# Heads of attention from two fp32r parts in row halves of the array, maxima of 1024 columns, a ring of half scores, and stacks staged by SP and copied by GpSimd

## The chip, the cores and the metric

One core of a Trainium2 chip runs the whole kernel. Its engines run side by side and wait for one another through semaphores: TensorE (products), VectorE, ScalarE, GpSimd (called Pool in the code) and SyncE (SP), which here issues nearly all DMAs. The metric is the device time of one execution in microseconds (us); lower is better.

## The reference, cut to what matters

Four transformer layers, each with its own attention, work on x of shape 2 x 1024 x 256 (two batches, 1024 tokens, 256 channels). Layers 1 and 3 have softmax attention with 16 heads of 16 channels; they are what the change touches. For each of the 2 x 16 heads it is

```
scores = scale * q @ k.T            # 1024 x 1024, over 16 channels
probs  = softmax(scores)            # over the keys; layer 3 adds a mask
head   = probs @ v                  # 1024 x 16
```

with q, k and v linear in the normalized x; layer 3 turns q and k by rotary tables first. An output projection, a residual sum and (layer 3) an MLP of 1024 channels follow. Layer 0 has linear attention over the heads, layer 2 one head of 256 channels; both are as they were. The scores feed an exponential, so they are wanted nearly exact in float32.

## The kernel before, in words

Every engine has its own program, written out by hand in the order in which it runs: `pe_*` for TensorE, `act_*` for ScalarE, `dve_*` for VectorE, `pool_*` for GpSimd and `sp_*` for SP. Nothing is scheduled by a planner. A semaphore counts up with each result; `at(name, stage, value)` gives the count for which a reader waits. So an instruction that waits holds all that stands behind it on its engine.

A headed layer `L` ("l1" or "l3") has two stages. In the first (`pe_qkv`, `act_qkv`, `dve_qkv`, `pool_qkv`) the tokens come in 4 chunks of 512, and 16 pieces (q or k, 128 channels, 512 tokens) leave PSUM. Each piece is split into three bf16 parts, whose sum is the float32 number to about its last bits: ScalarE writes part 0 and part 1, VectorE and GpSimd subtract (lines L876, L906, L879, L912). In layer 3 VectorE turns the piece first (L892, L895, L900). SP writes the parts to the DRAM tensor `PQK` (`sp_parts`).

In the second stage 32 heads run (`NH`), each of 8 tiles (`TT`) of 128 rows. For a head SP builds a stack of q and one of k in SBUF from `PQK` (`stack`): six products of parts (Q_PARTS against K_PARTS), 96 rows of 1024 bf16 columns, plus rows for the mask and the row maxima. Four slots (`LDS`) hold stacks. For a tile TensorE does four things:

- the maxima products, queries against all keys, in two halves of 512 columns, into banks 4 and 5 (`max_tile`, L1024). They run 12 tiles ahead of the scores. VectorE takes the maximum of each half (L1124) and the smaller of the two negated ones for a head (L1128).
- the score products, keys against queries, two halves into two neighbouring banks (`scores`, L1043). The row maximum enters as two rows of the q stack, so what leaves is score minus maximum.
- one exponential by ScalarE over both banks, 1024 columns (L1109), into `PT`.
- the value products in float32, four at once in column tiles of 32 (`values`, L1055); the column of ones in `Vc` gives the softmax sum. They come one tile behind the scores.

The maxima of head e+1 go round while head e runs: GpSimd splits them into two bf16 parts (L1143, L1146), TensorE turns them (`max_turn`, after tile 5, L1033), ScalarE copies them (L1095), and a DMA of SP puts them straight into the q stack (`max_row`, L1192). TensorE waits for that at the first scores of the head. SP's order for a head is: stack of head e+3, values of e+1, output store of e-1, row of e+1. GpSimd has nothing else in the heads but to split some weights in the last four (L415, L418). The heads are loops of four heads each on every engine.

## Time and profile before

| | |
|---|---|
| median of 3 runs | 1576.48 us (1575.05 to 1578.32) |
| span of the profiled execution | 1568.8 us; its own time beside the span is not listed |
| TensorE, VectorE, ScalarE, GpSimd busy | 92%, 74%, 53%, 21% of the span |
| DMA engines busy (queue q1) | 15.7% of 16 engines |
| granted TensorE clock, mean | 0.961 of 2.4 GHz |
| heads of layer 1 and layer 3 | from about 205 us to 605 us, and from 1040 us to 1449 us |

The span runs from the first to the last instruction. Busy shares are means over the whole span; stages differ, so what bounds a stage has to be read in that stage. A matmul's end is modelled, and matmuls overlap, so the distance between starts tells more than the length. L12 is line 12 of the kernel. SPq is SP's queue of DMA issues.

### The profile page before, as it was taken

The numbers are of one execution on the slowest core, as the hardware profiler recorded it, in microseconds if no ns is written. First come the engines' busy times: TensorE is split into PE (matmuls) and PEld (weight loads), VectorE is DVE, ScalarE is ACT, GpSimd is POOL, SyncE is SP. The second block draws the span as 40 slices with busy tenths as digits, with TensorE's granted clock in tenths as the row PEclk, the third lists the DMA queues.
The fourth block names the chain that finished last, engine by engine and source line by source line (L and its number), as shares of the span: only waits on it lengthen the run. The fifth ranks groups of instructions, "written<-read, shape, count | busy, mean of one in ns | idle before, by whom it ended". The sixth has DMA issues, their size and how long they took to land.

```text
span 1568.8 us, 28175 instructions
## 1 busy us (share of the span) xinstructions
PE 1439.3 (92%) x9496; PEld 780.6 (50%) x9496; DVE 1158.4 (74%) x1952; ACT 833.0 (53%) x1089; POOL 331.2 (21%) x360
## 2 busy tenths in 40 slices
PE   6978699999999997688987998889999999999798
PEld 5867423333333333565655897623333333334598
DVE  6668688888888888736553558988888888886432
ACT  3336446666666665232333723336666666666552
POOL 3545600000000013521225424500000000023320
PEclk9899879999999999899998999969999999999999
DMA  6001431111111121200000002311111111121101
GB/s 249 3 1 41 149 112 48 48 49 48 48 47 45 46 66 60 77 0 1 1 0 27 1 1 95 108 65 51 48 48 46 46 46 46 49 60 54 61 14 41
DMA packets 65499, 80.20 MB, mean 51 GB/s; under 512 B 6743, under 2 KB 47449, under 8 KB 65053
## 3 DMA queue, kind: packets, MB, share of 16 engines
q1 hardware_dynamic: 64716, 78.54, 15.7%
q8 instruction: 39, 0.64, 0.2%
q10 hardware_dynamic: 720, 0.83, 0.2%
q14 instruction: 24, 0.19, 0.0%
HBM read 51.50 MB, written 23.40 MB: 48 GB/s over the span
## 4 chain that ended last, share of the span: by engine, by line
PE 76%; DVE 14%; DMA 3%; issue 3%; POOL 2%; ACT 2%; SPq 1%; DVEq 0%; ACTq 0%
PE PS L1055 19%; PE PS L1024 18%; PE PS L1043 14%; PE PS L403 6%; PE PS L405 6%; PE PS L404 6%; PE PS L1394 2%; PE PS L402 2%; DVE xh L334 2%; DVE stats L295 1%; DVE arena L906 1%; DVE nmx L1124 1%; PE PS L529 1%; PE PS L1436 1%; DMA aux<-rd 1%
## 5 line engine op out<-in xcount | busy, mean ns | idle before, releaser
L1124 DVE TENSOR_REDUCE nmx<-PS 128x1 f32<-128x512 f32 x1024 | 685.0, 691 | 110.1 <-PE PS L1024 106.5
L1109 ACT ACTIVATE arena<-PS 128x1024 f32<-128x1024 f32 x512 | 524.3, 1024 | 274.1 <-PE PS L1043 272.7
L1024 PE MATMUL PS<-arena 97*128 97x512 bf16 x1024 | 405.3, 397 | 18.0 <-DVE nmx L1124 13.0
L1055 PE MATMUL PS<-arena,Vc 128*32 128x256 f32 x4096 | 344.9, 409 | 0.9 <-ACT arena L1109 0.9
L1043 PE MATMUL PS<-arena 99*128 99x512 bf16 x1024 | 308.7, 382 | 0.0
L1024 PEld LDWEIGHTS PS<-arena 97*128 97x128 bf16 x1024 | 98.6, 96 | 281.5 <-issue 117.6
L1055 PEld LDWEIGHTS PS<-arena,Vc 128*32 128x32 f32 x4096 | 112.8, 149 | 220.0 <-issue 208.3
L1143 POOL TENSOR_TENSOR msplit<-mx,zeros 128x8 bf16<-128x8 f32 x64 | 14.6, 228 | 762.8 <-DVE mx L1128 762.8
L1043 PEld LDWEIGHTS PS<-arena 99*128 99x128 bf16 x1024 | 99.9, 99 | 67.8 <-issue 10.4
L374 ACT ACTIVATE hT<-PS,ab 128x512 f32<-128x512 f32 x56 | 43.3, 780 | 98.7 <-PE PS L357 98.7
L382 POOL TENSOR_TENSOR hT_r<-hT,hT_r 128x512 fp32r<-128x512 f32 x48 | 65.2, 1366 | 117.0 <-ACT hT_r L374 116.2
L405 PE MATMUL PS<-split_r,arena_r 128*128 128x256 f32 (+1 forms) x288 | 84.9, 295 | 0.0
L1625 DVE TENSOR_TENSOR arena_r<-arena,arena_r 128x512 fp32r<-128x512 f32 x64 | 56.6, 915 | 34.2 <-ACT arena_r L1615 34.2
L460 DVE TENSOR_TENSOR X<-PS,X 128x512 f32<-128x512 f32 x40 | 27.0, 686 | 72.4 <-PE PS L405 66.0
L357 PE MATMUL PS<-ident,xh 128*128 128x128 f32 x224 | 34.0, 297 | 43.0 <-DVE xh L331 20.0
L403 PE MATMUL PS<-split_r,arena_r 128*128 128x256 f32 x256 | 72.5, 283 | 0.0
L404 PE MATMUL PS<-wM_r,arena_r 128*128 128x256 f32 x256 | 72.4, 283 | 0.0
L1615 ACT ACTIVATE arena<-PS,cols 128x512 f32<-128x512 f32 x64 | 45.1, 705 | 50.9 <-PE PS L405 47.3
L403 PE MATMUL PS<-hT_r,work_r 128*128 128x512 f32 x128 | 51.7, 404 | 7.6 <-POOL hT_r L382 6.8
L1394 PE MATMUL PS<-arena 128*128 128x512 f32 x128 | 57.5, 593 | 0.9 <-DVE arena L1519 0.9
L405 PEld LDWEIGHTS PS<-split_r,arena_r 128*128 128x128 f32 x288 | 55.1, 191 | 1.3
L906 DVE TENSOR_TENSOR arena<-arena,split 128x512 f32<-128x512 f32 x32 | 40.5, 1274 | 16.6 <-ACT split L876 14.5
(183 smaller groups left out, 2051.9 us busy)
## 6 DMA issues: line engine op xcount, KB each, us to landing
pqk<-split SPq DMA_DIRECT2D x32, 384.0 KB, 2.9
arena<-pqk SPq DMA_DIRECT2D x128, 96.0 KB
arena<-pqk SPq DMA_DIRECT2D x128, 64.0 KB
od<-OE SPq DMA_DIRECT2D x64, 128.0 KB
arena<-pqk SPq DMA_DIRECT2D x128, 32.0 KB
Vc<-arena SPq DMA_DIRECT2D x64, 64.0 KB, 3.8
aux<-od SPq DMA_DIRECT2D x16, 256.0 KB
aux<-rd SPq DMA_DIRECT2D x16, 256.0 KB
```

Of the source, the lines that this page charges most:

```text
L382: nc.gpsimd.tensor_tensor(hT_r[:, c % 2, 1, m, :], hT[:, c % 2, 1, m, :], hT_r[:, c % 2, 0, m, :].bitcast(F32), ALU.subtract).then_inc(S[" ...
L403: nc.tensor.matmul(out, lhs[0], rhs[0], start=start, stop=False)
L404: nc.tensor.matmul(out, lhs[0], rhs[1], start=False, stop=False)
L405: return nc.tensor.matmul(out, lhs[1], rhs[0], start=False, stop=stop)
L906: nc.vector.tensor_tensor(rest[:, i % 4, :], qk_f32[:, i % 4, :], parts[:, i % 4, 0, :], ALU.subtract).then_inc(S["r1"], 1)
L1024: nc.tensor.matmul(bank(4 + half), QS[0:MAX_ROWS, s, t * P:(t + 1) * P], KS[0:MAX_ROWS, s, half * CW:(half + 1) * CW], start=True, stop=Tr ...
L1043: last = nc.tensor.matmul(bank(2 * (t % 2) + half), KS[0:EXP_ROWS, s, t * P:(t + 1) * P], QS[0:EXP_ROWS, s, half * CW:(half + 1) * CW], st ...
L1055: last = nc.tensor.matmul(PS[32 * j:32 * j + 32, 6 + e % 2, 0:256], Vc[:, e % 2, :, t], PT[:, t % 4, 256 * j:256 * j + 256], start=(t == 0 ...
L1109: nc.scalar.activation(PT[:, t % 4, :], bank2(2 * (t % 2)), ACT.Exp, scale=HEADS[L]["scale"]).then_inc(S["exp"], 1)
L1124: nc.vector.tensor_reduce(nmx[:, e % 4, r:r + 1], bank(4 + r % 2), AX.X, ALU.max, negate=True).then_inc(S["max_used"], 1)
L1394: last = nc.tensor.matmul(bank(2 * (n % 2) + half), QT2[:, k, n * P:(n + 1) * P], KT2[:, k, b * T + half * CW:b * T + (half + 1) * CW], st ...
L1625: nc.vector.tensor_tensor(G_r[:, c % 2, 1, f, :], G[:, c % 2, 1, f, :], G_r[:, c % 2, 0, f, :].bitcast(F32), ALU.subtract).then_inc(S["gel ...
```

## The change

- **Two parts for three.** A piece is split into two fp32r parts, high and low. ScalarE writes the high part (in layer 1 both copies come straight from PSUM), GpSimd subtracts; VectorE has no part in the split any more. A stack holds three products (high x high, high x low, low x high): 48 rows instead of 96, of 4 bytes instead of 2. `PQK` stores each part as often as the stack needs it, so a stack is 48 whole rows of 4 KB. Three DMAs write a piece.
- **Row halves.** Each stack lies twice in its slot: rows 0 to 48 for the maxima products, rows 64 to 114 for the score products, which have the maxima's two rows and a row of ones besides. A maxima product and a score product take turns, half by half.
- **Maxima of 1024 columns.** The halves go to two neighbouring banks (4 and 5, or 6 and 7), and one reduction takes both. The step that joined two halves is gone. The maxima products run 14 tiles ahead.
- **Ring of half scores.** Banks 0 to 2 are a ring of three halves; one exponential takes 512 columns. The turned maxima pass through the ring too. Bank 3 holds the head's output, alone. The value products of two tiles come together, after every second tile.
- **Stacks staged.** SP loads a head's stacks into one staging tile each for q and k (`Qst`, `Kst`), four DMAs of 48 rows. GpSimd copies them into the slot (`copy_stack`). SP may load the next stack only when both copies are done. The turned maxima go the same way: a DMA to `mstage`, then a copy by GpSimd (`max_row`). The turn comes after tile 3 (`TURN`) instead of 5.
- The loops over heads are written out. `dve_heads_out` for the first batch comes inside VectorE's heads.

The core of the diff:

```diff
-PARTS = 3
-Q_PARTS = (0, 0, 0, 1, 1, 2)
-K_PARTS = (0, 1, 2, 0, 1, 0)
-ROW_MASK = HD * len(Q_PARTS)
-ROW_MAX = ROW_MASK + 1
-MAX_ROWS = ROW_MASK + 1
-EXP_ROWS = ROW_MASK + 3
+PARTS = 2
+STACK = 3
+GROUP = 64
+SUM_ROWS = HD * STACK
+MAX_ROWS = SUM_ROWS + 1
+ROWS_AT = 3
+EXP_ROWS = SUM_ROWS + ROWS_AT
+ROWS_USED = GROUP + EXP_ROWS
 LDS = 4
+RING = 3
+LEAD = 14
+TURN = 3
...
+        PQK = nc.dram_tensor("pqk", (2, NH, STACK, HD, T), F32, kind="Internal").ap()
...
+        def act_split(act, L, i):
+            if HEADS[L]["rope"]:
+                act.wait_ge(*at("rot", L, i + 1))
+                nc.scalar.copy(pieces_r[:, i % 4, 0, :], pieces[:, i % 4, 1, :]).then_inc(S["qk_high"], 1)
+                return
+            col = HEADS[L]["col"] + i % (2 * CC)
+            act.wait_ge(*at("qkp", L, i + 1))
+            piece_free(act, L, i)
+            nc.scalar.activation(pieces[:, i % 4, 1, :], bank(4 + 2 * (i % 2)), ACT.Identity,
+                                 bias=cols[:, col:col + 1])
+            nc.scalar.activation(pieces_r[:, i % 4, 0, :], bank(4 + 2 * (i % 2)), ACT.Identity,
+                                 bias=cols[:, col:col + 1]).then_inc(S["qk_used"], 1)
...
+        def copy_stack(pool, L, e):
+            s = e % LDS
+            pool.wait_ge(*at("staged", L, 16 * STAGED[L] * (e + 1)))
+            if e >= LDS:
+                pool.wait_ge(*at("ring_full", L, RING_AT[TT * (e - LDS) + TT - 1, 1] + 1))
+            nc.gpsimd.tensor_copy(QS_r[0:ROWS_USED, s, :], Qst[0:ROWS_USED, :]).then_inc(S["stack"], 1)
+            nc.gpsimd.tensor_copy(KS_r[0:ROWS_USED, s, :], Kst[0:ROWS_USED, :]).then_inc(S["stack"], 1)
...
+            def ring_bank(item):
+
+                if item >= RING:
+                    pe.wait_ge(*at("ring_used", L, item - RING + 1))
+                return item % RING
...
+            def max_half(g, half):
+                e, t = g // TT, g % TT
                 s = e % LDS
-                if t == 0 and half == 0:
-                    pe.wait_ge(*at(f"stack_{s}", L, v4(it, e, 16 * HEADS[L]["loads"])))
-                r = 2 * t + half
-                if it is not None or 16 * e + r >= 2:
-                    pe.wait_ge(*at("max_used", L, v(it, 16, e, r - 1)))
-                nc.tensor.matmul(bank(4 + half), QS[0:MAX_ROWS, s, t * P:(t + 1) * P],
-                                 KS[0:MAX_ROWS, s, half * CW:(half + 1) * CW],
-                                 start=True, stop=True).then_inc(S["max_scores"], 1)
-
-            def max_turn(it, e):
-
-                pe.wait_ge(*at("max_split", L, v(it, 1, e, 1)))
-                if it is not None or e >= 2:
-                    pe.wait_ge(*at("out_used", L, v(it, 1, e, -1)))
-                nc.tensor.transpose(PS[:, 6 + e % 2, 256:320].bitcast(BF16)[0:16, 0:P], msplit[:, e % 4, :],
-                                    identb[:, :]).then_inc(S["max_turned"], 1)
-
-            def scores(it, e, t):
+                last = nc.tensor.matmul(bank(4 + 2 * (g % 2) + half), QS_r[0:MAX_ROWS, s, t * P:(t + 1) * P],
+                                        KS_r[0:MAX_ROWS, s, half * CW:(half + 1) * CW], start=True, stop=True)
+                if half:
+                    last.then_inc(S["max_scores"], 1)
...
+            def score_half(u, half, b):
+                e, t = u // TT, u % TT
                 s = e % LDS
+                rows_ = slice(GROUP, GROUP + EXP_ROWS)
+                nc.tensor.matmul(bank(b), KS_r[rows_, s, t * P:(t + 1) * P],
+                                 QS_r[rows_, s, half * CW:(half + 1) * CW],
+                                 start=True, stop=True).then_inc(S["ring_full"], 1)
...
+            for u in range(TILES):
+                e, t = u // TT, u % TT
+                g = u + LEAD
+                if e == NH - 2 and t == TT - 2:
+                    pe.wait_ge(*at("max_used", L, TILES))
+                    pe_heads_out(pe, L, 0)
                 if t == 0:
+                    pe.wait_ge(*at("max_row", L, e + 1))
+                if g < TILES:
+                    max_ready(g)
                 for half in range(2):
+                    b = ring_bank(RING_AT[u, half])
+                    if g < TILES:
+                        max_half(g, half)
+                    score_half(u, half, b)
+                if t == TURN and e + 1 < NH:
+                    turn(e + 1)
+                if u and u % 2 == 0:
+                    values(u - 2)
+                    values(u - 1)
+            values(TILES - 2)
+            values(TILES - 1)
...
+            for g in range(TILES):
+                dve.wait_ge(*at("max_scores", L, g + 1))
+                nc.vector.tensor_reduce(nmx[:, g // TT % 4, g % TT:g % TT + 1], bank2(4 + 2 * (g % 2)), AX.X, ALU.max,
+                                        negate=True).then_inc(S["max_used"], 1)
...
+            def split_max(e):
+                pool.wait_ge(*at("max_used", L, TT * (e + 1)))
+                if e >= 2:
+                    pool.wait_ge(*at("ring_full", L, RING_AT["turn", e - 2] + 1))
+                nc.gpsimd.tensor_tensor(msplit_r[:, e % 2, 0:8], nmx[:, e % 4, :], zeros8[:, :],
                                         ALU.add).then_inc(S["max_hi"], 1)
+                pool.wait_ge(*at("max_hi", L, e + 1))
+                nc.gpsimd.tensor_tensor(msplit_r[:, e % 2, 8:16], nmx[:, e % 4, :], msplit_r[:, e % 2, 0:8].bitcast(F32),
                                         ALU.subtract).then_inc(S["max_split"], 1)
 
+            def max_row(e):
+                pool.wait_ge(*at("stack", L, 2 * min(NH, e + 3)))
+                pool.wait_ge(*at("max_staged", L, 16 * (e + 1)))
+                nc.gpsimd.tensor_copy(QS_r[GROUP:GROUP + ROWS_AT, e % LDS, :], mstage[GROUP:GROUP + ROWS_AT, :]
+                                      ).then_inc(S["max_row"], 1)
+                pool.wait_ge(*at("max_row", L, e + 1))
+            split_max(0)
+            max_row(0)
+            for e in range(NH):
+                if e + 3 < NH:
+                    copy_stack(pool, L, e + 3)
+                if e + 1 < NH:
+                    split_max(e + 1)
+                    max_row(e + 1)
+                if e == NH - 4:
+                    pool.wait_ge(*loaded)
+                if 0 <= e - (NH - 4) < len(weights):
+                    split_weights(pool, *weights[e - (NH - 4)])
...
+            def stack(e):
+                if e:
+                    sp.wait_ge(*at("stack", L, 2 * e))
+                if e % H == 0:
+                    b = e // H
+                    row = MD[b * H:b * H + 1, :] if L == "l3" else ins["zeros"]
+                    sp.dma_start(Kst[SUM_ROWS:GROUP + 1:GROUP - SUM_ROWS, :], row.to_broadcast([2, T])
+                                 ).then_inc(S["mask_row"], 16)
+                    sp.wait_ge(*at("mask_row", L, 16 * (b + 1)))
+                for qk, dst in ((0, Qst), (1, Kst)):
+                    for g in (0, GROUP + ROWS_AT):
+                        sp.dma_start(dst[g:g + SUM_ROWS, :], PQK[qk, e].rearrange("s d t -> (s d) t")
+                                     ).then_inc(S["staged"], 16)
+            def max_row(e):
+                sp.wait_ge(*at("ring_used", L, RING_AT["turn", e] + 1))
+                if e:
+                    sp.wait_ge(*at("max_row", L, e))
+                sp.dma_start(mstage[GROUP + 1:GROUP + ROWS_AT, :].rearrange("p (t c) -> p t c", t=TT),
+                             mrow[:, e % 4, :]).then_inc(S["max_staged"], 16)
...
```

TensorE in the middle of the heads. Before, from one tile's value products over a tile with its two maxima products (L1024), two score products (L1043) and four value products (L1055) to the next:

```order
L1055 MATMUL PS<-arena,Vc 32x256 x4
L1023 REGISTER_ALU
L1024 MATMUL PS<-arena 128x512
L1043 MATMUL PS<-arena 128x512 x2
L1023 REGISTER_ALU
L1024 MATMUL PS<-arena 128x512
L1049 REGISTER_ALU
L1055 MATMUL PS<-arena,Vc 32x256 x4
```

In the changed kernel the same place has maxima products at L1011, score products at L1020, value products at L1037 and the turn at L1027:

```order
L1037 MATMUL PS<-arena,Vc 32x256 x8
L1011 MATMUL PS<-arena_r 128x512
L1020 MATMUL PS<-arena_r 128x512
L1011 MATMUL PS<-arena_r 128x512
L1020 MATMUL PS<-arena_r 128x512
L1027 MATMUL PS<-ident,msplit 16x128
L1011 MATMUL PS<-arena_r 128x512
L1020 MATMUL PS<-arena_r 128x512
L1011 MATMUL PS<-arena_r 128x512
L1020 MATMUL PS<-arena_r 128x512
L1037 MATMUL PS<-arena,Vc 32x256 x8
```

The two kinds of 128x512 products now alternate one by one, and the eight value products of two tiles stand together.

GpSimd in the heads, before (the split of one head's maxima, twice):

```order
L1143 TENSOR_TENSOR msplit<-mx,zeros 128x8
L1146 TENSOR_TENSOR msplit<-mx,msplit 128x8
L1142 REGISTER_ALU
L1143 TENSOR_TENSOR msplit<-mx,zeros 128x8
L1146 TENSOR_TENSOR msplit<-mx,msplit 128x8
```

and in the changed kernel, for one head and the start of the next (L921 and L922 copy the staged stacks `work`, L1132 the staged row `xh`):

```order
L921 CAST arena_r<-work 115x1024
L922 CAST arena_r<-work 115x1024
L1122 TENSOR_TENSOR msplit<-nmx,zeros 128x8
L1125 TENSOR_TENSOR msplit<-nmx,msplit 128x8
L1132 CAST arena_r<-xh 3x1024
L921 CAST arena_r<-work 115x1024
L922 CAST arena_r<-work 115x1024
```

Three copies of 1024 columns per head stand on GpSimd where nothing stood, and the stack copies of a head come behind the row copy of the head before.

SP in the heads, before, one head (L1173 stack, L1181 values, L1187 output, L1192 maxima):

```order
L1173 DMA arena<-pqk 48x1x1024
L1173 ISA
L1173 DMA arena<-pqk 32x1x1024
L1173 ISA
L1173 DMA arena<-pqk 16x1024
L1173 ISA
L1173 DMA arena<-pqk 48x1x1024
L1173 DMA arena<-pqk 32x1x1024
L1173 DMA arena<-pqk 16x1024
L1181 ISA
L1181 DMA Vc<-arena 128x128
```

and in the changed kernel, one head (L1162 stack, L1175 values, L1179 output, L1169 maxima) and the next stack:

```order
L1162 DMA work<-pqk 48x1024 x4
L1175 DMA Vc<-arena 128x128
L1179 DMA od<-OE 4x32x256
L1169 DMA xh<-mrow 2x8x128
L1162 DMA work<-pqk 48x1024 x4
```

The order of the four kinds is kept; a stack has four DMAs instead of six, of twice the bytes in all, and goes to the staging tile.

## Rows read from the trace of the kernel before

**Rows 1.** The page, busy time, share and instructions of each engine

```profile
PE 1439.3 (92%) x9496; PEld 780.6 (50%) x9496; DVE 1158.4 (74%) x1952; ACT 833.0 (53%) x1089; POOL 331.2 (21%) x360
```

**Rows 2.** Windows: us, busy and (x) instructions per engine, clock, DMA share, GB/s

```profile
300.00:400.00 100.00, 100.00 (x770) 34.25 (x767) 86.12 (x135) 68.14 (x80) 3.19 (x16) 1.00 0.15 47
960.00:1022.00 62.00, 53.01 (x281) 44.25 (x279) 61.48 (x80) 24.40 (x39) 31.79 (x22) 0.99 0.30 100
1022.00:1040.00 18.00, 13.81 (x25) 2.56 (x26) 16.94 (x28) 2.15 (x3) 2.43 (x4) 0.50 0.23 77
...
1443.00:1447.00 4.00, 4.00 (x38) 1.19 (x38) 0.00 (x0) 3.54 (x4) 0.00 (x0) 1.00 0.11 33
```

**Rows 3.** The page's costliest groups: line, operation, count, busy us, mean ns, idle before

```profile
L1124 DVE TENSOR_REDUCE nmx<-PS 128x1 f32<-128x512 f32 x1024 | 685.0, 691 | 110.1 <-PE PS L1024 106.5
L1109 ACT ACTIVATE arena<-PS 128x1024 f32<-128x1024 f32 x512 | 524.3, 1024 | 274.1 <-PE PS L1043 272.7
```

**Rows 4.** Timeline of one tile in layer 1's heads: start us, length us, engine

```profile
401.17 0.39 PE L1024 MATMUL PS<-arena 97*128 97x512 bf16 x1
...
401.39 0.60 PE L1043 MATMUL PS<-arena 99*128 99x512 bf16 x2
401.60 1.34 DVE L1124 TENSOR_REDUCE nmx<-PS 128x1 f32<-128x512 f32 x2 [0.23 <-PE PS L1024]
...
401.83 0.38 PE L1024 MATMUL PS<-arena 97*128 97x512 bf16 x1
...
402.14 0.67 PE L1055 MATMUL PS<-arena,Vc 128*32 128x256 f32 x8
...
402.75 0.39 PE L1024 MATMUL PS<-arena 97*128 97x512 bf16 x1
```

**Rows 5.** Timeline of layer 3's heads: first maxima row, first scores, last values

```profile
1037.08 0.74 SPq L1192 DMA_DIRECT2D arena<-mrow  x1
...
1039.94 1.06 PE L1043 MATMUL PS<-arena 99*128 99x512 bf16 x2
...
1448.75 0.67 PE L1055 MATMUL PS<-arena,Vc 128*32 128x256 f32 x8 [0.47 <-ACT arena L1109]
```

**Rows 6.** Timeline of layer 2's MLP, TensorE: first and last of six fp32r products

```profile
898.53 0.39 PE L404 MATMUL PS<-hT_r,work_r 128*128 128x512 f32 x1
...
899.67 0.39 PE L403 MATMUL PS<-hT_r,work_r 128*128 128x512 f32 x1
```

**Rows 7.** Groups by shape, VectorE

```profile
L906 DVE TENSOR_TENSOR arena<-arena,split 128x512 f32<-128x512 f32 x32 | 40.5, 1274 | 16.6 <-ACT split L876 14.5 <-POOL split L912 2.1
...
L1529 DVE TENSOR_REDUCE nm<-PS 128x1 f32<-128x1024 f32 x16 | 19.5, 1220 | 11.6 <-PE PS L1394 11.6
...
L948 DVE MEMSET arena<- 3x4096 f32 x2 | 6.9, 3472 | 1.8 <-issue 1.8
```

**Rows 8.** Timeline of layer 2, ScalarE: two neighbouring copies from PSUM

```profile
737.62 0.58 ACT L1458 COPY aux<-PS 128x512 f32<-128x512 f32 x1 [5.83 <-PE PS L405]
738.10 0.59 ACT L1495 COPY arena<-PS 128x512 f32<-128x512 f32 x1
```

**Rows 9.** Timeline of layer 3's last heads, GpSimd: a cast of weights

```profile
1389.22 1.04 POOL L415 CAST work_r<-wM 128x1024 fp32r<-128x1024 f32 x1
```

**Rows 10.** Timeline of SP's issues for one head in layer 1

```profile
410.10 4.49 SPq L1173 DMA_DIRECT2D arena<-pqk  x6
414.76 0.58 SPq L1181 DMA_DIRECT2D Vc<-arena  x1
415.52 0.66 SPq L1187 DMA_DIRECT2D od<-OE  x1
```

**Rows 11.** DMA in 210 to 580 us (queue: packets, MB, share; issues: KB, us to landing)

```profile
q1 hardware_dynamic: 16801, 19.01, 17.0%
...
Vc<-arena SPq DMA_DIRECT2D x30, 64.0 KB, 3.9
...
arena<-od SPq DMA_DIRECT2D x1, 64.0 KB, 2.4
```

476 lines of the change are left out of this document (190 added, 286 removed).

## Prediction

> **What bounds the kernel now.** The page's busy shares (92% for TensorE) [rows 1] are an average over stages, so I read the stages next. In the middle of the heads TensorE is busy for all of 100 us at full clock, VectorE for 86.1, ScalarE for 68.1, and the DMA engines for 15% [rows 2]; the costliest groups are the half-tile maxima on VectorE (1024 x 0.691 us) and the exponentials (512 x 1.024 us) [rows 3]. The timeline of one tile gives TensorE's cycle: maxima product at 401.17, two score products from 401.39, second maxima product at 401.83, value products at 402.14, next tile at 402.75 [rows 4]. So a tile costs 1.58 us: products 0.22 each, 0.09 for going over to the value products' 32-column tiles (0.31 - 0.22), and 0.61 for the values with the way back. 770 TensorE instructions in 100 us [rows 2], 12 a tile and one turn in 8 tiles, give the same 1.575. VectorE's two reductions take 1.34 of it and wait. A head is 12.6 us, TensorE bound. The heads of layer 3 last from 1039.94 to 1449.4, 409.5 us [rows 5]: 32 x 12.6 and 6.3 more (output projection of the first batch, start at half clock). Layer 1 has the same pace. Ahead of the heads of layer 3 VectorE is the bound, busy 61.5 of 62 us, TensorE 53.0 [rows 2].
>
> **TensorE after.** The maxima product uses rows 0 to 48 of the array, the score product rows 64 to 114, issued alternately. Six fp32r products of 512 columns in a row start 0.228 us apart, weight loads included [rows 6]; so the type costs 0.01 each. If the halves run at once, two tiles cost 4 x 0.227 = 0.91, one switch 0.09, and the values at most 2 x 0.61: 2.22, or 8.9 a head, with the turn 9.2. If they run one after the other, 8 x 0.227 + 0.09 + 1.22 = 3.13 at most, and 2.95 if only one of two ways back is paid: with the turn 12.1 to 12.8 a head. No row of before shows two row halves; the value products, 8 instructions of 256 columns on four column tiles in 0.67 us [rows 4] where one product of 512 columns is counted 0.39, show that column tiles overlap. I take "at once". By the Trainium skill (TensorE: Matmul & The Clock Gate, measured speedup vs the span model) four row tiles gave 3.07 times the throughput, not 4; by that a pair would take 0.30 and a head 9.8, still below the period found next, and the serial case would be the unlikely one.
>
> **VectorE after.** One reduction of 1024 columns per tile. The 1024-column reduction of layer 2 takes 1.220 us [rows 7]; two neighbours of 0.691 fill 1.34 [rows 4], so neighbours overlap by 0.02 to 0.04: 1.20 a tile, 9.6 a head.
>
> **ScalarE after.** Two exponentials of 512 columns. Copies of 512 from PSUM last 0.58 but start 0.48 apart [rows 8]; so 16 x 0.48 and two smaller copies, at most 8.6 a head. By whole durations it would be 10.2, as much as the loop below. Three banks of ring are enough to feed it: the first group of values waits only for the tile two back, so at most one group (0.61) and one product (0.39 to land) stand between a freed bank and its next score, against two filled banks, 0.96.
>
> **The loop through GpSimd and SP.** This is what I think sets the pace. Per head: (1) GpSimd copies two stacks, 115 x 1024: a cast of 1024 columns in the heads takes 1.04 [rows 9], with the gap 1.12, twice 2.24; (2) only then SP may issue the next stack into the same staging tiles, four DMAs of 192 KB: six such issues took 4.49 now, 0.75 each with register work, 0.70 without: 2.8; (3) SP then issues the values load and the output store, 0.58 and 0.66 with gaps, 1.3 [rows 10]; (4) only behind these stands the maxima's row. Its landing: in the idle start of layer 3 it was issued at 1037.08 and the score products that wait for it began at 1039.94, with TensorE busy until then: at most 2.86 [rows 5]; the quickest landing of a DMA in the heads is 2.4, that of the values load 3.9 [rows 11]. I take 2.6. (5) GpSimd copies the row, 3 x 1024, again 1.12, and only then turns to the next head's stacks. Sum 2.24 + 2.8 + 1.3 + 2.6 + 1.12 + 0.1 for semaphores = 10.2; with the handover to TensorE **10.3 a head**. The turn is ready in time: TensorE gives it after tile 3 (about 5 us into the head), ScalarE copies it by 5.9, SP comes to it at 6.4. GpSimd's own work, 3.4 + 0.5, leaves it idle 6 us a head. By the Trainium skill (DMA: Bandwidth & Descriptors, anatomy of one DMA) a DMA costs 2.0 us and its bytes at 436 GB/s; with 2.0 the loop is 9.7 and VectorE would bound, 38 us less than my sum. No landing of [rows 11] is below 2.4.
>
> **Traffic.** A head now reads 786 KB for stacks where it read 384, with 192 for values and output: 980 KB. In the heads 19.01 MB kept 16 engines busy 17.0% of 370 us [rows 11]: 302 GB/s while busy, so 3.2 us a head, less than the 4.1 in which it is issued. The row finds the queues nearly empty.
>
> **Ahead of the heads.** VectorE loses 16 subtractions of 1.274 and a memset of 3.47 per layer [rows 7]. In layer 3, where it bounds, 23.8 us come off, but TensorE's 53 of 62 us allow 9 (bounds 0 and 16). In layer 1 VectorE isn't the bound; the memset's 3.5 is given back, since GpSimd gets six copies and SP three issues per piece instead of one, and the last stack, a row of ones and the maxima's row come one after another: net +3 over both layers. The lead is 14 reductions of 1.20 for 12 x 1.34, nothing. Together -6.
>
> **Sum.** Heads: 64 x (12.6 - 10.3) = 147. 1568.8 - 147 - 6 = 1416 of span. The profiled execution's time beside its span isn't given; the median of the runs is 7.7 above the span, and I add that: **1423 us**.
>
> **Rivals.** (a) VectorE sets the pace: the row lands in 2.0 or SP issues faster. 9.6 a head: 45 less, 1378. For it: the terms of the loop are rounded up; against: each was measured. It is the low bound. At the high end the row lands like the values load, 3.9: 11.6 a head, 83 more, 1506, or 1515 with nothing gained ahead of the heads. (b) The change doesn't do what it says: the halves run one after the other. 12.4 a head, 13 less than now, 1557. For it: each fp32r product brings its weight load, and no row shows a row tile. (c) Slower: the stacks clog the queues. Their rows go to 48 partitions at a time, 4 KB each; if such rows move at 40% of 302 GB/s, a head's 980 KB take 8.1 us from 2.3 on, the row issued behind them lands near 12.8, and with its copy the head lasts 13.9: 64 x 1.3 = 83 more, 1654. It decides from a landing of 4.9 us on (12.6 a head). For it: the staging tile is single, so nothing hides a late transfer; against: the mean in [rows 11] holds 2 KB rows to few partitions already. (d) TensorE waits about a fifth of its time and the granted clock falls: in 1022 to 1040 it was 0.50 (the 1.2 GHz level) with 25 products in 18 us, and it takes 44% of the heads at that level to lose all that is won. Against: between 1443 and 1447, with no maxima products, it stayed at 1.00 [rows 2], and the tile after is denser than that lead.
>
> **How the numbers follow.** The forecast with its bounds, 1375 to 1515: 0.74; below 1375 0.04. (b) 0.10, of which 0.08 faster by a little (0.05 below 1535, where the halves overlap in part), 0.02 slower. (c) 0.06. (d) 0.03. A loss and a gain that cancel 0.03. The forecast's bounds leave out 0.26; reaching into (b), to **1375 to 1535**, they leave out about 0.20. Faster by over 0.2% (about what a measurement of this kernel can tell) 0.86, within it 0.03, slower 0.11.
>
> **What would show it.** Right: an unbroken score product starting within 0.05 us of each maxima product; reductions of about 1.22 us; head period 10.2 to 10.4, with TensorE's longest wait at a head's first tile, for GpSimd's row copy; GpSimd's stack copies 1.04; the row's DMA issued about 6.4 us after the first stack copy. Wrong: no such wait and a period of 9.6 (a); score products 0.22 behind the maxima products and a period above 12 (b); the row's DMA landing after more than 4.9 us (c); a granted clock below 0.9 in the heads (d); or ScalarE without gaps, its exponentials 0.59 apart.

## The result and the profile after

The changed kernel takes **1558.6 us** (median of 4 runs, 1556.8 to 1566.2); the kernel before, run beside it, 1575.8. The ratio is 0.9895 with a 95% interval of 0.9871 to 0.9918: faster by 17 us where 153 were forecast, and outside the range. Medians here are over all runs of a kernel; ratios and their intervals leave out a slow run, of which runs 8 and 12 below have one each.

The page after: busy time by engine, then (line, operation, count, busy us, mean ns, idle before) the groups that answer to [rows 1] and [rows 3].

```profile
span 1554.9 us, 24780 instructions
PE 1326.2 (85%) x9496; PEld 849.4 (55%) x9496; DVE 1034.5 (67%) x1341; ACT 828.2 (53%) x1569; POOL 524.9 (34%) x552
...
L1110 DVE TENSOR_REDUCE nmx<-PS 128x1 f32<-128x1024 f32 x512 | 608.9, 1220 | 163.1 <-PE PS L1011 162.8
L1099 ACT ACTIVATE arena<-PS 128x512 f32<-128x512 f32 x1024 | 544.6, 604 | 231.7 <-PE PS L1020 227.9
L1011 PE MATMUL PS<-arena_r 49*128 49x512 f32 x1024 | 413.3, 482 | 112.7 <-POOL arena_r L1132 46.9
L1020 PE MATMUL PS<-arena_r 51*128 51x512 f32 x1024 | 405.3, 473 | 2.7 <-ACT arena L1099 2.7
```

TensorE fell from 1439 to 1326 us of busy time, and of the 113 only 17 reached the end. No engine is full any more: the time went into waiting. The timeline shows where (layer 1; a pair of tiles from 398.87 and the start of the next at 401.53; start, length, engine; to be read against [rows 4]):

```profile
398.87 0.49 PE L1011 MATMUL PS<-arena_r 49*128 49x512 f32 x1
398.87 0.50 PE L1020 MATMUL PS<-arena_r 51*128 51x512 f32 x1
399.20 0.39 PE L1011 MATMUL PS<-arena_r 49*128 49x512 f32 x1
399.21 0.39 PE L1020 MATMUL PS<-arena_r 51*128 51x512 f32 x1
399.41 2.07 ACT L1099 ACTIVATE arena<-PS 128x512 f32<-128x512 f32 x4 [0.77 <-PE PS L1020]
399.44 0.39 PE L1011 MATMUL PS<-arena_r 49*128 49x512 f32 x1
399.44 0.39 PE L1020 MATMUL PS<-arena_r 51*128 51x512 f32 x1
399.63 2.35 DVE L1110 TENSOR_REDUCE nmx<-PS 128x1 f32<-128x1024 f32 x2 [0.47 <-PE PS L1011]
400.06 0.50 PE L1011 MATMUL PS<-arena_r 49*128 49x512 f32 x1 [0.22 <-ACT arena L1099]
400.06 0.50 PE L1020 MATMUL PS<-arena_r 51*128 51x512 f32 x1
400.49 1.10 PE L1037 MATMUL PS<-arena,Vc 128*32 128x256 f32 x16
401.20 1.03 POOL L1132 CAST arena_r<-xh 3x1024 fp32r<-3x1024 f32 x1 [5.57 <-DMA xh<-mrow]
401.53 0.50 PE L1011 MATMUL PS<-arena_r 49*128 49x512 f32 x1
```

The row halves do run at once: each score product (L1020) starts within 0.01 us of its maxima product (L1011). The fourth pair of products waits: it could follow the third after 0.34 and comes after 0.62 (399.44 to 400.06), put down to ScalarE's exponentials. They are fed late in turn, with 0.77 idle ahead of four in 2.07. A usual pair is 2.65 (401.53 less 398.87 is 2.66), and the pair with the turn 3.14 (from 395.73 to 398.87): 3 x 2.65 + 3.14 = 11.1 us a head. I read the heads' lengths off the starts of GpSimd's row copies: in layer 1, 31 of them make 367.9 us and in layer 3 362.8. At 11.1 they would be 344.1; the other 42.5 are mostly in heads of 12 to 22 us, eight in each layer. The longest, 21.1 and 22.0, stand where the first batch ends. SyncE there (issues):

```profile
415.59 1.71 SPq L1162 DMA_DIRECT2D work<-pqk  x4
417.34 0.53 SPq L1175 DMA_DIRECT2D Vc<-arena  x1
417.92 0.56 SPq L1179 DMA_DIRECT2D od<-OE  x1
423.06 0.60 SPq L1184 DMA_DIRECT2D Rs<-od  x1
423.71 2.48 SPq L1263 DMA_DIRECT2D aux<-od  x4
426.29 0.69 SPq L1169 DMA_DIRECT2D xh<-mrow  x1
```

It issues the last store of the batch at 417.92, waits 5 us for it, reads the sums, loads 1 MB of outputs, and only then sends the row (426.29), which lands late as well; in the other heads the row is issued 1.8 us after the store. GpSimd's copy of it:

```profile
433.18 1.03 POOL L1132 CAST arena_r<-xh 3x1024 fp32r<-3x1024 f32 x1 [15.35 <-DMA xh<-mrow]
```

Ahead of the heads the time grew. First scores and last value products of layer 1 before (for layer 3 before see [rows 5]: 1039.94 and 1448.75):

```profile
205.13 1.06 PE L1043 MATMUL PS<-arena 99*128 99x512 bf16 x2
...
615.94 0.67 PE L1055 MATMUL PS<-arena,Vc 128*32 128x256 f32 x8 [0.47 <-ACT arena L1109]
```

and after, of layers 1 and 3:

```profile
228.36 0.79 PE L1020 MATMUL PS<-arena_r 51*128 51x512 f32 x1
...
616.10 0.67 PE L1037 MATMUL PS<-arena,Vc 128*32 128x256 f32 x8 [0.34 <-ACT arena L1099]
...
1051.75 0.79 PE L1020 MATMUL PS<-arena_r 51*128 51x512 f32 x1
...
1434.39 0.67 PE L1037 MATMUL PS<-arena,Vc 128*32 128x256 f32 x8 [0.34 <-ACT arena L1099]
```

The first scores come 23.2 us later in layer 1. From layer 1's last values to layer 3's first scores it takes 11.7 longer (435.7 for 424.0). From first scores to last values layer 1 fell from 410.8 to 387.7 and layer 3 from 408.8 to 382.6. Behind the heads 0.5 is lost. The books of the two profiled executions close: 23.2 + 11.7 - 23.1 - 26.2 + 0.5 = -13.9, and their spans are 1554.9 and 1568.8. (The medians of the runs differ by 17.2.)

### The profile page after: what moved, and what is told of

Its sections match the earlier page's. It is cut to its first block, busy times and chain, and to the rows that moved or that the text cites. A ratio compares the mean times of both kernels' runs of the same rounds, so it can differ in the third digit from the quotient of the medians.

```text
span 1554.9 us, 24780 instructions
## 1 busy us (share of the span) xinstructions
PE 1326.2 (85%) x9496; PEld 849.4 (55%) x9496; DVE 1034.5 (67%) x1341; ACT 828.2 (53%) x1569; POOL 524.9 (34%) x552
## 4 chain that ended last, share of the span: by engine, by line
PE 58%; ACT 9%; DMA 9%; DVE 7%; SPq 4%; POOL 3%; issue 3%; POOLq 0%; ACTq 0%
PE PS L1037 16%; PE PS L1011 16%; ACT arena L1099 8%; PE PS L414 6%; PE PS L415 6%; PE PS L416 6%; DMA xh<-mrow 3%; PE PS L1383 3%; PE PS L413 2%; DMA pqk<-arena_r 2%; SPq L982 2%; DVE xh L345 1%; PE PS L1020 1%; SPq L1162 1%; PE PS L1425 1%
## 5 line engine op out<-in xcount | busy, mean ns | idle before, releaser
L1110 DVE TENSOR_REDUCE nmx<-PS 128x1 f32<-128x1024 f32 x512 | 608.9, 1220 | 163.1 <-PE PS L1011 162.8
L1099 ACT ACTIVATE arena<-PS 128x512 f32<-128x512 f32 x1024 | 544.6, 604 | 231.7 <-PE PS L1020 227.9
L1011 PE MATMUL PS<-arena_r 49*128 49x512 f32 x1024 | 413.3, 482 | 112.7 <-POOL arena_r L1132 46.9
L1020 PE MATMUL PS<-arena_r 51*128 51x512 f32 x1024 | 405.3, 473 | 2.7 <-ACT arena L1099 2.7
L1011 PEld LDWEIGHTS PS<-arena_r 49*128 49x128 f32 x1024 | 178.9, 197 | 344.9 <-issue 152.4
L1037 PE MATMUL PS<-arena,Vc 128*32 128x256 f32 x4096 | 291.0, 402 | 0.7 <-ACT arena L1099 0.7
L1037 PEld LDWEIGHTS PS<-arena,Vc 128*32 128x32 f32 x4096 | 137.7, 145 | 100.4 <-issue 41.9
L1132 POOL CAST arena_r<-xh 3x1024 fp32r<-3x1024 f32 x64 | 66.0, 1031 | 365.3 <-DMA xh<-mrow 365.3
L1020 PEld LDWEIGHTS PS<-arena_r 51*128 51x128 f32 x1024 | 173.7, 190 | 14.6 <-ACT arena L1099 13.4
L921 POOL CAST arena_r<-work 115x1024 fp32r<-115x1024 f32 x64 | 66.6, 1040 | 85.7 <-PE PS L1020 47.0
L922 POOL CAST arena_r<-work 115x1024 fp32r<-115x1024 f32 x64 | 66.3, 1036 | 0.0
```

Of the source, the lines that this page charges most:

```text
L921: nc.gpsimd.tensor_copy(QS_r[0:ROWS_USED, s, :], Qst[0:ROWS_USED, :]).then_inc(S["stack"], 1)
L922: nc.gpsimd.tensor_copy(KS_r[0:ROWS_USED, s, :], Kst[0:ROWS_USED, :]).then_inc(S["stack"], 1)
L1011: last = nc.tensor.matmul(bank(4 + 2 * (g % 2) + half), QS_r[0:MAX_ROWS, s, t * P:(t + 1) * P], KS_r[0:MAX_ROWS, s, half * CW:(half + 1) * ...
L1020: nc.tensor.matmul(bank(b), KS_r[rows_, s, t * P:(t + 1) * P], QS_r[rows_, s, half * CW:(half + 1) * CW], start=True, stop=True).then_inc( ...
L1037: last = nc.tensor.matmul(PS[32 * j:32 * j + 32, 3, 0:256], Vc[:, e % 2, :, t], PT[:, u % 4, 256 * j:256 * j + 256], start=(t == 0), stop= ...
L1099: nc.scalar.activation(PT[:, u % 4, half * CW:(half + 1) * CW], bank(item % RING), ACT.Exp, scale=HEADS[L]["scale"]).then_inc(S["ring_used ...
```

## The experiments

Each kernel is the changed one with the edit named, unless it says otherwise. Times are medians of 4 runs; the kernel before gave 1576.1, 1574.9, 1574.5 and 1574.7 in the four groups of runs.

**1. Values after every tile.**

```
-                if u and u % 2 == 0:
-                    values(u - 2)
+                if u:
                     values(u - 1)
```

> The value products of a tile stand behind the scores of the next tile, one group of four at a time, in place of two groups after every second tile; nothing else moves. Theory A (the ring of three, met in pairs, sets the head: TensorE stands on ScalarE and ScalarE on TensorE in turn, 2.65 us for two tiles): ScalarE has its next scores ready while TensorE does a group of values, its pause of 0.58 to 0.78 us in each pair goes, and two tiles take about 2.4 us, the busy time of TensorE and of VectorE; an undisturbed head falls from 11.0 to 9.7 to 10.3 us and the time by 40 to 70 us, to about 1500. Rival B (the loop of GpSimd and SyncE over the stacks and the row of maxima sets the head, at 11.0 where 10.3 was forecast): the idle time goes over to waits for the row, the head stays at 11.0 and the time within 5 us of 1558.

1604.1 us, ratio 1.0145 (1.0070 to 1.0219): slower, neither as A nor as B said. Both halves of the reason can be read. Where the clock was high a tile took 1.27 us (2.54 for two, where A said about 2.4), and one tile a head 2.14, because the next head's values wait for ScalarE's copy of the output (L1083): head 11.0. And TensorE's granted clock stayed at 0.50, the 1.2 GHz level, after layer 3's start:

```profile
1070.00:1120.00 50.00, 48.21 (x261) 16.59 (x263) 26.84 (x22) 24.74 (x49) 10.81 (x16) 0.50 0.26 58
1124.00:1140.00 16.00, 14.37 (x135) 6.05 (x137) 13.15 (x12) 12.53 (x25) 4.96 (x9) 1.00 0.41 97
```

261 TensorE instructions in 50 us against 135 in 16: a head lasts 18.4. In the changed kernel's heads such stretches lasted at most about 24 us.

**2 and 3. The block at the batch's end one head later; the row ahead of the stacks.**

```
-                if e == H:
+                if e == H + 1:      # and ahead of store(e - 1)
```

> The block of SyncE at the first batch's end (wait for the last stores, read the sums, load the outputs) stands one head later, ahead of that head's store. Theory A (SyncE stands on a store that it has only just issued, and the row of maxima is queued behind it): the head of 21 to 22 us in each layer becomes one of 11 to 12, and the time falls by 16 to 20 us, to about 1540. Rival B (the heads around the boundary are long because of the traffic, and the wait only moves): the long heads keep their sum and the time stays within 5 us of 1558.

```
-                if e + 4 < NH:
-                    stack(e + 4)
                 ...
                 if e + 1 < NH:
                     max_row(e + 1)
+                if e + 4 < NH:
+                    stack(e + 4)
```

> In each head SyncE issues values, store and the row of maxima first and the four loads of the coming stacks behind them; before, the loads went first. Theory A (the row lands late because the loads' descriptors stand ahead of it in the queues, 3.5 to 4.5 us against 2.0 in the quiet prologue; in some heads TensorE then waits, and its clock falls to 0.50): the row lands in 2.0 to 2.6 us, the heads of 13 to 14 us go, undisturbed heads stay at 11.0 since the ring sets them, and the time falls by 20 to 30 us, to about 1533. Rival B (the loop over row and stacks sets every head): undisturbed heads fall too, to about 10, and the time by 60 or more. Rival C (the loads, later by the row and the store, make GpSimd's copies late): heads grow and the time rises by 5 to 20 us.

1553.0 (ratio 0.9850, 0.9806 to 0.9894) and 1553.3 us (0.9850, 0.9808 to 0.9892). In 2 the wait is gone, the row is issued 2 us late, and it lands 7.5 us after, behind the megabyte (434.21 to 441.73): the long head is 17.7 and 19.8, so 1553.0 where A said about 1540. In 3 the landing is what A said; issue and copy, first in the changed kernel, then here:

```profile
397.50 0.65 SPq L1169 DMA_DIRECT2D xh<-mrow  x1
...
401.20 1.03 POOL L1132 CAST arena_r<-xh 3x1024 fp32r<-3x1024 f32 x1 [5.57 <-DMA xh<-mrow]
```

```profile
330.85 0.66 SPq L1169 DMA_DIRECT2D xh<-mrow  x1
...
332.98 1.03 POOL L1132 CAST arena_r<-xh 3x1024 fp32r<-3x1024 f32 x1 [3.99 <-DMA xh<-mrow]
```

Here 3.70 us falls to 2.13; over all 64 rows the median falls from 3.2 to 2.07. Most heads become 11.1 us to a tenth, where they had scattered from 9.8 to 14.2. They don't become shorter: the loop over GpSimd and SyncE is not what sets 11.1. The gain (5 us) is a quarter of what I expected: the long heads at the batch's end (21.0 in both layers) and four heads on (15.1) stayed.

**4. Pieces written as 128 rows.**

```
-"pqk", (2, NH, STACK, HD, T)
+"pqk", (2, STACK, NH, HD, T)
-dst = PQK[qk, h0:h0 + H // 2, :, :, t0:t0 + CW]                # 8 x 16 x 512 a piece
+dst = PQK[qk, :, h0:h0 + H // 2, :, t0:t0 + CW].rearrange("s h d t -> s (h d) t")
-PQK[qk, e].rearrange("s d t -> (s d) t")
+PQK[qk, :, e].rearrange("s d t -> d s t")
```

> The DRAM copy of the parts of Q and K is laid out with the part ahead of the head, so that a piece is written as 128 rows of 2 KB, no longer as 8 by 16 by 512, and the rows of a stack are read in the order dimension, part. Same bytes, same number of transfers. Theory A (a transfer whose slowest dimension is 8 is spread over 8 of the 16 DMA engines, and the stretch ahead of the heads is bound by them at about 200 GB/s with a DMA share of 0.5): the writes run at twice that pace, the share goes over 0.8 in that stretch or the stretch shrinks, the first scores come 10 to 18 us earlier in layer 1 and 5 to 10 in layer 3, and the time falls by 15 to 28 us, to about 1537. Rival B (SyncE's three issues for each piece set the pace, or the 0.5 is how such small packets run): issues stay at 1.2 us each, and the time stays within 5 us of 1558.

1524.7 us, ratio 0.9680 (0.9633 to 0.9728): 34 us off, more than expected. Windows of the stretch ahead of layer 1's heads in the changed kernel and here (last columns: clock, DMA share, GB/s), and the issues for three pieces:

```profile
170.00:190.00 20.00, 13.47 (x55) 10.22 (x56) 2.33 (x4) 6.32 (x10) 5.23 (x5) 0.77 0.56 194
190.00:205.00 15.00, 6.50 (x31) 4.88 (x29) 4.57 (x6) 2.53 (x4) 9.79 (x8) 0.73 0.61 214
```

```profile
187.50 6.42 SPq L982 DMA_DIRECT2D pqk<-arena_r  x6
```

```profile
170.00:190.00 20.00, 13.74 (x61) 9.66 (x59) 7.08 (x10) 5.06 (x8) 9.92 (x9) 0.85 0.84 263
190.00:205.00 15.00, 11.75 (x22) 5.24 (x21) 11.91 (x12) 1.54 (x2) 5.48 (x7) 0.50 0.83 247
```

```profile
177.04 3.54 SPq L982 DMA_DIRECT2D pqk<-arena_r  x6
```

(Two stretches of each kernel at the same times; they hold much the same work, and not exactly.) Same bytes and same number of transfers, but the engines' share goes from 0.56 to 0.84, the rate from 194 to 263 GB/s, and six issues take 3.54 us instead of 6.42, so I take the issues to have been held back by full queues. Counted in the trace every 20 ns from 170 to 190 us, the number of packets on the way at once is most often 8 in the changed kernel (495 of 1000 instants) and 16 here (388 of 1000): not a matter of small packets, as B had it, since the writes' packets are of 2 KB in both. The first row copy comes 18.3 us earlier in layer 1 (208.93 for 227.22) and 33.0 in layer 3. That 33.0 is 18.3, 3.2 in layer 1's heads and 11.5 between the layers, so the stretches ahead of the heads give back 30. The Trainium skill (DMA: Bandwidth & Descriptors, why a DMA increments its semaphore by 16 and not by 1) states it: the slowest dimension of both patterns gives the number of engines, the largest up to 16 that divides both. By that 8 x 16 x 512 gets 8 of 16; the trace agrees, with a share near one half while issues stood in line. I had left this rule out of the prediction, and the price with it.

**5. Half of VectorE's reduction.**

```
-bank2(4 + 2 * (g % 2)), AX.X        scale=HEADS[L]["scale"]
+bank(4 + 2 * (g % 2)), AX.X         scale=0.25 * HEADS[L]["scale"]
```

> VectorE's reduction reads only the first 512 of the 1024 columns of maxima (the maxima of the other half are left out, and the exponentials run at a quarter of the scale to stay finite); nothing else changes, so the same products, copies and loads run. It takes away one suspected bound, VectorE's 1.22 us per tile. Theory A (two tiles take 2.65 us because TensorE's fourth score waits for a bank of the ring; VectorE, 2.45 to 2.50 us for two, is just under it): pairs stay at 2.60 to 2.65 us and an undisturbed head at 10.9 to 11.1, the time falls by at most 8 us, from the stretch ahead of the heads. Rival B (VectorE sets the head: 8 times 1.25 and a turn): pairs fall to 2.4 us, the head to 10.2 and the time by 40 us or more.

1553.0 us, ratio 0.9857 (0.9823 to 0.9891). A reduction takes 0.69, and the rest stays as it was:

```profile
326.08 0.39 PE L1011 MATMUL PS<-arena_r 49*128 49x512 f32 x1
...
326.70 0.49 PE L1011 MATMUL PS<-arena_r 49*128 49x512 f32 x1 [0.22 <-ACT arena L1099]
...
327.23 0.69 DVE L1110 TENSOR_REDUCE nmx<-PS 128x1 f32<-128x512 f32 x1 [0.26 <-PE PS L1011]
```

Between third and fourth products there is still 0.62, and heads are at 11.1. VectorE does not set the changed kernel's pace.

**6. The block behind the row** (of the same head, `if e == H:` after `max_row(e + 1)`).

> SyncE's block at the first batch's end (wait for the stores, read the sums, load 1 MB of outputs) stands behind the row of maxima of that head. In the run where it stood one head later but still ahead of a row, the row was issued nearly on time and landed 7.5 us after, behind the loads of the outputs, and the long head shrank only from 21.1 to 17.7 us. Theory A (both the wait and the megabyte ahead of the row make the long head): it becomes 11 to 13 us in each layer and the time falls by 15 to 20 us, to about 1541. Rival B (the wait for the stores only holds back the next stacks instead): the next head or two grow by as much and the time stays within 5 us of 1553.

1549.5 us, ratio 0.9843 (0.9811 to 0.9874): 9 us off, half of what A said. The heads of 21.1 and 22.0 are 12.0 and 11.7, as A said, but the ones behind them, 12.3 before, grew to 14.7 and 15.4, so B had a part of it. The row of that next head lands late: issued at 430.06, copied at 436.97. The loads of the outputs are themselves 8 x 16 x 512.

**7 and 8. Edits 3, 4 and 6 together; the same with values after every tile and the output's copy ahead of the second tile's exponentials** (`t == 0 and half == 1` for `t == 1 and half == 0`).

> Three edits together: pieces written as 128 rows (alone -34 us), row of maxima ahead of the stacks (alone -5), the block of the batch's end behind the row. If the causes are separate terms, they add: -34, -5 and 18 for the block, and the time is about 1500; undisturbed heads stay at 11.1 us because the ring is not touched. If the clock takes part of it (each long head that goes lets another one fall), 1510 to 1520.

> The three edits of the kernel above, and the value products after every tile with ScalarE's copy of the head's output ahead of the second tile's exponentials in place of behind the first of them. In the run with value products after every tile alone, a tile took 1.27 us (VectorE back to back), one tile per head 2.14 us because the values of the next head waited for that copy, and the clock stayed at its lower level for up to 55 us at a time. Theory A (the copy's place costs 0.6 of the 0.87 us; ring and pairs are off the path): an undisturbed head takes 10.3 to 10.6 us against 11.1, and if the clock holds as in the kernel above the time is 35 us under that kernel's, near 1465. Rival B (with less idle time between groups the order still lets the clock stay low for tens of us): stretches of heads at 18.4 us, and the time lies over the kernel above, 1510 to 1550.

1511.1 us, ratio 0.9592 (0.9558 to 0.9625), and 1507.3 us, 0.9500 (0.9430 to 0.9570). In 7 heads are 11.1 us, and the causes add: -34, -5 and -9 alone, -47.5 together; the forecast of 1500 had 18 for the block. In 8 heads are 10.4 to 10.5, as A said, but B's slow stretches come too: heads of 15 to 18 us, 7 of them. The intervals of 7 and 8 overlap: in time the two can't be told apart.

**9 and 10. The loads at the batch's end spread over heads**, on 7 and on 8: one chunk of outputs (512 KB) behind the row in head H, one in H + 1, the inverse sums in the same way in H + 3 and H + 4; GpSimd, not SyncE, waits for the mask row; and

```
+                if e + 1 < NH:
+                    split_max(e + 1)
                 if e + 3 < NH:
                     copy_stack(pool, L, e + 3)
                 if e + 1 < NH:
-                    split_max(e + 1)
                     max_row(e + 1)
```

> The kernel of three edits (pieces as 128 rows, row ahead of the stacks, block behind the row; 1511.1 us), with its remaining long heads taken apart: the outputs' and the inverse sums' loads of 1 MB at the batch's end go out as two of 512 KB, one per head, each behind a row; the mask row is waited for by GpSimd and not by SyncE; GpSimd splits the maxima ahead of its copies of the stacks. Theory A (long heads of 12.5 to 17.6 us, some 20 us a layer over 11.1 together, come from rows queued behind such megabytes and turns behind copies, and the fall of the clock after them): heads of 12 us or more are down to two or three a layer and the time falls by 12 to 25 us, to about 1493. Rival B (TensorE's clock falls for another reason, the loads are innocent): the same number of long heads, time within 5 us of 1511.

> The same edits on the kernel with value products after every tile and the early copy of the head's output (1507.3 us, heads of 10.4 to 10.5). Theory A (the clock's falls follow from late rows): with them go the stretches at 1.2 GHz, which in that kernel's profile held about 60 us in the heads behind the first one, and the time falls by 25 to 45 us, to about 1470. Rival B (in this order the clock falls anyway): heads of 15 to 18 us remain and the time is 1495 to 1510.

1488.6 us, ratio 0.9465 (0.9440 to 0.9491), and **1452.9 us, 0.9234 (0.9215 to 0.9253)**, 122 us under the kernel before. In 9 the 31 heads take 347.8 us in each layer, 3.7 over 31 x 11.1. In 10, which gained more than A said, three of 62 heads are over 12 us (12.3, 12.2 and, at layer 3's start, 14.8); the clock, which in 8 had been at 0.50 for whole heads, held for 320 us:

```profile
215.00:535.00 320.00, 317.25 (x2950) 132.61 (x2943) 296.14 (x244) 273.48 (x548) 105.91 (x153) 1.00 0.41 100
```

So in these kernels the low stretches behind the first heads came with late rows, and went with them (the edits of 10 came together, and no run takes them apart); TensorE is busy for 99% here.

**11. Kernel 10 with half of VectorE's reduction.**

> The kernel of the run before in this list, with VectorE's reduction over 512 of the 1024 columns (the maxima of the other columns are left out and the exponentials run at a quarter of the scale). Here the ring is off the path, so what bounds a head next shows. Theory A (VectorE, 8 times 1.25 and some 0.4 at the turn, makes the 10.4): undisturbed heads fall to 9.3 to 9.8, TensorE's and ScalarE's own sums. Rival B (the loop over GpSimd's copies, SyncE's issues and the row, forecast at 10.3 a head, is the floor): heads stay at 10.3 to 10.5.

1457.8 us, ratio 0.9254 (0.9201 to 0.9306). Heads stay at 10.4 as B said, but neither theory named the floor. One tile of TensorE, from 330.45 on, with VectorE's reduction:

```profile
330.45 0.50 PE L1012 MATMUL PS<-arena_r 49*128 49x512 f32 x1
...
330.79 0.39 PE L1012 MATMUL PS<-arena_r 49*128 49x512 f32 x1
...
331.12 0.67 PE L1038 MATMUL PS<-arena,Vc 128*32 128x256 f32 x8
331.22 0.69 DVE L1109 TENSOR_REDUCE nmx<-PS 128x1 f32<-128x512 f32 x1 [0.57 <-PE PS L1012]
331.72 0.49 PE L1012 MATMUL PS<-arena_r 49*128 49x512 f32 x1
```

0.34, 0.33 and 0.60: 1.27 a tile with VectorE idle for 0.57. Eight and a turn make 10.4. GpSimd's row copy at 338.20 ends 1.7 us before the next head's first product (340.89), so the loop has slack. TensorE's own spacing is what is left; that is read off the trace and not shown by an experiment.

**12. Kernel 10 with the maxima 16 tiles ahead** (`LEAD = 16`, `TURN = 1`).

> The second kernel of this list with the maxima 16 tiles ahead of the scores in place of 14 and the turn after a head's second tile in place of its fourth: the row of maxima has 2.5 us more to land before TensorE needs it, for 2 more tiles ahead of the heads (2.5 to 4 us a layer). Theory A (late rows are what is left of the disturbances): undisturbed heads stay at 10.4, long ones nearly go, and the time is 5 to 20 us below the kernel with 14. Rival B (no row is late any more after the other edits): slower than it by 3 to 6 us, the longer lead.

1449.1 us, ratio 0.9184 (0.9145 to 0.9223), beside 0.9234 (0.9215 to 0.9253) for 10: the intervals overlap, and it can't be told from 10.

**13. Half of the exponentials** (on the changed kernel; the value products read the half that exists twice).

```
-PT[:, u % 4, half * CW:(half + 1) * CW], bank(item % RING)
+PT[:, u % 4, half * CW:half * CW + CW // 2], bank(item % RING)[:, 0:CW // 2]
```

> On the changed kernel itself: ScalarE's exponentials cover 256 of the 512 columns of each bank (the other half is left out, and the value products read the half that exists twice, so that TensorE's work stays the same). Theory A (the ring: TensorE's fourth score of a pair waits for an exponential of 0.52 to 0.60 us, and the turn's copy for another): with exponentials of about 0.35 us the wait of 0.28 us per pair goes, pairs fall from 2.65 to 2.37 to 2.45 us, the turn's pair to 2.9 or less, and an undisturbed head from 11.1 to 9.9 to 10.3; the time falls by 35 to 60 us. Rival B (TensorE's own spacing of products makes 2.65): the head stays at 10.9 to 11.1 and the time within 8 us of 1558.

1522.2 us, ratio 0.9663 (0.9628 to 0.9699): 36 us off. The first, third and fourth maxima products of a pair and the first of the next, and VectorE's eight reductions from 338.15 on:

```profile
339.82 0.49 PE L1011 MATMUL PS<-arena_r 49*128 49x512 f32 x1
...
340.62 0.50 PE L1011 MATMUL PS<-arena_r 49*128 49x512 f32 x1
...
340.96 0.39 PE L1011 MATMUL PS<-arena_r 49*128 49x512 f32 x1
...
342.31 0.50 PE L1011 MATMUL PS<-arena_r 49*128 49x512 f32 x1
```

```profile
338.15 9.73 DVE L1110 TENSOR_REDUCE nmx<-PS 128x1 f32<-128x1024 f32 x8 [0.42 <-PE PS L1011]
```

From third to fourth products it is now 0.34, the pair is 2.49, and VectorE runs eight reductions back to back in 9.73. The last two heads of each layer take 10.1 to 10.2 where they took 11.1; the others scatter, most of them from 9.9 to 11.4. With the exponentials short, the wait at the ring is gone and VectorE binds: this shows the ring as the cause of 11.1.

**14. Kernel 10 with value products of 128 columns.**

> On the kernel of 1452.9 us (value products after every tile, heads of 10.4 us): each value product covers 128 of its 256 columns (half of the queries are left out). Taking half of VectorE's reduction away had left that head at 10.4 and a tile at 1.27 us. Theory A (TensorE's own work is the bound there: 0.34 for one half of maxima and score, 0.33 for the other, 0.60 for the values): a tile falls by 0.05 to 0.2 us, until VectorE's 1.22 to 1.25 us binds it, so to 1.23 to 1.25, an undisturbed head to 10.0 to 10.2 and the time by 10 to 20 us. Rival B (GpSimd, SyncE and the row bound it at 10.3 to 10.4): nothing moves. Theory A also holds TensorE's idle time before the next maxima to grow where VectorE holds it.

1677.4 us, ratio 1.0661 (1.0623 to 1.0700): with less work it is 224 us slower than kernel 10, and neither theory foresaw it. The clock never rose in the heads:

```profile
210.00:560.00 350.00, 349.75 (x2379) 143.62 (x2377) 243.97 (x201) 223.74 (x442) 86.23 (x125) 0.50 0.33 82
```

Heads are 14.3 us at the 1.2 GHz level. It doesn't answer its question at the high level, as a tile there was never seen; that rests on run 11.

## Why the prediction was wrong

That the halves run at once was right. What sets the pace was not, and three steps of the sum failed: the ring, the end of the first batch and the stretches ahead of the heads. Of the 136 us between forecast and result, 51 are the pace of a usual head (64 x 0.8). 47 are what the heads take beyond their usual pace: 60 over 64 x 11.1 now, where it was 13 over 64 x 12.6. 41 are the stretches ahead. 4 come back, since the median lies 3.7 above the profiled span and not 7.7.

- **TensorE after** (at once, 8.9 to 9.2 a head). "At once" holds. The size was low: within a tile the second half's pair of products starts 0.33 to 0.34 after the first half's, where I had 0.227; between tiles it is 0.23, as forecast. From the last pair to the values it is 0.43 for 0.32, and two groups of values take 1.04 for at most 1.22. Free of waits two tiles are 0.34 + 0.23 + 0.34 + 0.43 + 1.04 = 2.38 in this order (worked out from the rows above, not seen alone), 9.5 a head and more with the turn; in the order tile by tile one is 1.27, 10.4 a head (run 11). No run shows why 0.34 in one place and 0.23 in the other.
- **VectorE after** (9.6). 9.73, run 13. Right. **ScalarE** starts exponentials 0.52 apart (four in 2.07), where I had 0.48: 8.3 a head, and 8.9 with its two smaller copies (0.37 and 0.24), for 8.6.
- **"Three banks of ring are enough to feed it": the step that failed for the pace.** Its own numbers didn't bear it out: 0.61 + 0.39 is 1.00, against 0.96. I asked whether ScalarE runs dry, from its side, and held the groups of values to come one at a time. The code gives two groups together after every second tile. Meanwhile ScalarE runs out, then needs four exponentials in a row, and TensorE's fourth score waits for the first of them: 0.28 a pair, and the turn, an item of the same ring, 0.5 a head. 11.1. Run 13 takes it away by shorter exponentials, run 8 by another order.
- **The loop through GpSimd and SP** (10.3, setting the pace). It does not. Terms: copies 2.0 for two (2.24 taken), four issues 1.70 (2.8), values and store 1.1 (1.3), landing 3.2 in the median behind the stacks (2.6), row copy 1.03 (1.12): with 0.1 for semaphores that is 9.1, below my sum and hidden under 11.1. Run 3 shortened its landing without shortening a head, and in run 11 the row is early at 10.4. The sign I had named for the loop, TensorE's longest wait for the row copy, is there all the same: 46.9 of 112.7 us on the page. In the trace that is 12 waits, 37.5 us of it in four, at each layer's first head and at each batch end; for the exponentials the maxima products wait 44.1 us in 215 places. The 2.0 us that the prediction takes from the Trainium skill (DMA: Bandwidth & Descriptors, anatomy of one DMA) is given there for DMAs that GpSimd issues. The trace agrees for SyncE's row too: 2.07 from issue to copy in the median of run 3.
- **Traffic** ("the row finds the queues nearly empty"). It finds the four stack loads issued just ahead: 3.2 in the median against 2.07. Alone it costs little, about 5 us (run 3); some heads lose 3 us, and at one of them TensorE's clock stood at 0.50 for about 12 us. Rival (c) has this mechanism at a size that doesn't decide; (d) is seen in short stretches only.
- **What the sum lacked: the end of the first batch.** The diff moves SyncE's block from head NH - 3, where the stores it waits for are long done, to head H, where the last has just been issued. I costed it at nothing without naming it; 10 to 11 us a layer. Runs 2, 6 and 9 take it apart into a wait and a megabyte ahead of a row.
- **Ahead of the heads** (-6). +35. Whatever VectorE's relief was worth, the pieces now go out as three transfers each, on 8 engines, and bound the stretch. Run 4 gives back 30 of it by the layout alone: between the layers it is back at 424.1 (424.0 before), and layer 1's first scores come 4.9 late. The pieces' bytes have doubled as well (32 x 384 KB, now 96 x 256 KB); net of VectorE's relief, that costs no more than those 5. I had priced the issues, not where they go.
- **Slips that change no term of the sum.** A pair at 0.30 gives, with the prediction's other terms, 10.0 a head and 10.3 with the turn, not 9.8, so it wasn't below the loop. With a landing of 2.0 the loop's 9.7 still stands over VectorE's 9.6. The 44% in (d) isn't worked out from rows; at the low level a head took 18.4 in run 1 and 14.3 in run 14.

What stays open: why run 14's clock stayed low, how much of run 12's row slack is worth anything, and what makes the 0.34 within a tile.

## What to carry to other kernels

Ask of a ring not whether the consumer's mean rate fits but which producer instruction is the first to need the bank that the slowest consumer step still holds, in the order of the code. Cost a moved block by what it waits for at its new place, and look at what is queued behind it. A transfer's slowest dimension is part of its price: 8 here cost 30 us ahead of the heads, for no byte more. An engine shown as the bound can be tested by halving its work; but take the clock of TensorE into the reading of every such run.

## What the runs showed of the hardware

- Two fp32r products in different row halves of the array (49 and 51 rows, 512 columns) start within 0.01 us of each other. The next pair follows at 0.23 to 0.24 from one tile to the next, so twice the throughput of full-height ones 0.228 apart [rows 6], but at 0.33 to 0.34 from a tile's first half to its second, 1.36 times the throughput.
- Less work for TensorE can leave its clock at 1.2 GHz: with value products of 128 columns it stood at 0.50 for 350 us in which it was busy throughout, in the order in which 256 columns ran at 1.00 for 320 us. Before both the clock was at 0.50.
- A stretch with writes of 8 x 16 x 512 from 128 partitions ran with a DMA share of 0.56 at 194 GB/s and most often 8 packets at once, the one with the same bytes as 128 rows at 0.84, 263 GB/s and 16. But four stack loads from the second layout took 2.5 us to issue instead of 1.7.
- A row of 8 KB lands in 2.07 us (median of run 3) where no stack load stands ahead of it, and in 3.2 behind 768 KB of them (3.70 in the row shown).
